# The feed-forward input transposed by DMA from SBUF to SBUF instead of on TensorE

### Which function is being tuned?

```python
t = _to_tokens(x)                                     # 1024 x 512
t = t + _L1_attn_ref(_ln_t(t), g, wq, wk, wv, wo)     # linear attention, ends in Y @ wo.T
t = t + _L1_ffn_ref(_ln_t(t), weight, bias)           # the feed-forward product

def _L1_ffn_ref(x, weight, bias):
    weight_bin = jnp.sign(weight - jnp.mean(weight))
    scale_gamma = jnp.mean(jnp.abs(weight))
    y = jnp.dot(x, weight_bin * scale_gamma) + bias
    return jnp.round(jnp.clip(y, -1.0, 1.0) * 7.0) / 7.0
```

### What was edited?

`to_zT`, `cT_hi` and `cT_lo` go. Each tile of `t_tok` is instead split before it is transposed: ScalarE casts the high half into `z_st` as soon as `t2(tt)` is done, GpSimd subtracts to get the low half beside it, and SyncE issues one transposing DMA of the tile's 128 x 1024 fp16 values from `z_st` (in the place of `V`) to `z_tr` (the same memory as `zTh` and `zTl`, which holds the scaled queries until the second `YF` is done). TensorE does all of `WO` and then all of `FF`, and each `FF(tt)` waits for the DMA of its own tile. GpSimd's powers for the variances move among the subtractions.

```diff
+        z_st = V[:].rearrange("p t e -> p (t e)")[:, 0:TT * 2 * C].rearrange("p (t c) -> p t c", c=2 * C)
+        z_tr = f16v(R2, 4 * T, 2 * CT * T).rearrange("p (k t) -> p k t", t=T)
...
 # SyncE
+            sp.wait_ge(yf_ok, 2 * CT)
+            for tt in range(TT):
+                sp.wait_ge(z_lo_ok, tt + 1)
+                sp.dma_start_transpose(z_tr[:, :, tt * P:(tt + 1) * P], z_st[:, tt, :]).then_inc(zT_in[tt], 16)
             for tt in range(F_SHARED):
...
 # TensorE
             def FF(tt):
-                if tt % 4 == 0:
-                    pe.wait_ge(zT_lo, tt + 1)
+                pe.wait_ge(t2_ok, tt + 1)
+                pe.wait_ge(zT_in[tt], 16)
                 dst, t = PS[:, BK[tt], :], slice(tt * P, (tt + 1) * P)
                 if tt == TT - 1:
+                    pe.wait_ge(f1_ok, 2)
...
-            for tt in range(3, 6):
+            for tt in range(3, TT):
                 WO(tt)
-            to_zT(0)
-            WO(6)
-            WO(7)
-            FF(0)
-            FF(1)
-            to_zT(1)
-            for tt in range(2, TT):
+            for tt in range(TT):
                 FF(tt)
...
 # ScalarE
-            t_var(0)
-            t_var(1)
+            def z_hi(tt):
+                act.wait_ge(t2_ok, tt + 1)
+                affine(z_st[:, tt, 0:C], t_tok[:, tt, :]).then_inc(z_hi_ok, 1)
+
+            for tt in range(2):
+                z_hi(tt)
+                t_var(tt)
             Y_hi(1)
-            for tt in range(2, 6):
+            for tt in range(2, TT):
+                z_hi(tt)
                 t_var(tt)
-            for hf in range(HF):
-                if hf == 1:
-                    t_var(6)
-                    t_var(7)
-                    f_over7(0)
-                for i in range(4 * hf, 4 * hf + 4):
-                    cT_hi(i, BK, zTh, zT_mm, zT_hi)
+            f_over7(0)
...
 # GpSimd
+            def z_low(tt):
+                pool.wait_ge(z_hi_ok, tt + 1)
+                nc.gpsimd.tensor_tensor(z_st[:, tt, C:2 * C], t_tok[:, tt, :], z_st[:, tt, 0:C], ALU.subtract).then_inc(z_lo_ok, 1)
...
+                if hf == 0:
+                    z_low(0)
+                    z_low(1)
+            for tt in range(2, 5):
+                z_low(tt)
+            power(az[:, 0:4], vz[:, 0:4], z_pow_in, 1, z_pow)
+            for tt in range(5, TT):
+                z_low(tt)
+            power(az[:, 4:8], vz[:, 4:8], z_pow_in, 2, z_pow)
...
 # VectorE
-            for i in range(4):
-                cT_lo(i, BK, zTl, zTh, zT_hi, zT_lo)
             t2(6)
...
             F(1)
-            for i in range(4, 8):
-                cT_lo(i, BK, zTl, zTh, zT_hi, zT_lo)
             z_scale(1)
```

More of the change, by code:

```diff
@@ L272, in build @@
         nm_ok, tss_ok = sem("nm_ok"), sem("tss_ok")
-        zT_mm, zT_hi, zT_lo, ff_mm, f1_ok, f7_ok, f2_ok, f_ok, f_ok_p = sem("zT_mm"), sem("zT_hi"), sem("zT_lo"), sem("ff_mm"), sem("f1_ok"), sem("f7_ok"), sem("f2_ok"), sem("f_ok"), sem("f_ok_p")
+        z_hi_ok, z_lo_ok, zT_in = sem("z_hi_ok"), sem("z_lo_ok"), [sem(f"zT_in{tt}") for tt in range(TT)]
+        ff_mm, f1_ok, f7_ok, f2_ok, f_ok, f_ok_p = sem("ff_mm"), sem("f1_ok"), sem("f7_ok"), sem("f2_ok"), sem("f_ok"), sem("f_ok_p")
         cs_mm, ws_ok = sem("cs_mm"), sem("ws_ok")
@@ L705, in _ @@
             RAW_LO(3, range(4))
[L707 to L714, removed]
             def PROJ(n):
@@ L791, in FF @@
                 for c in range(CT):
-                    if tt % 4 == 0:
-                        pe.wait_ge(zT_hi, tt + c + 1)
                     pe.matmul(dst, zTh[:, c, t], wsg[:, c, :], start=(c == 0), stop=False)
                 for c in range(CT):
-                    if tt % 4 == 0:
-                        pe.wait_ge(zT_lo, tt + c + 1)
                     ins = pe.matmul(dst, zTl[:, c, t], wsg[:, c, :], start=False, stop=(c == CT - 1))
@@ L1017, in bc_evac @@
                 affine(bc[:, hf, :], PS[:, 7, :], 1.0 / WS).then_inc(bc_ok, 1)
[L1019 to L1022, removed]
             def EXP(e):
@@ L1196, in _ @@
                     nc.gpsimd.tensor_tensor(Yl[:, q, half(hf)], Yf[:, hf, q, :], Yh[:, q, half(hf)], ALU.subtract).then_inc(yl_p, 1)
-            for hf in range(HF):
-                power(az[:, 4 * hf:4 * hf + 4], vz[:, 4 * hf:4 * hf + 4], z_pow_in, hf + 1, z_pow)
+                if hf == 0:
[7 more added lines that the diff above has]
+            power(az[:, 4:8], vz[:, 4:8], z_pow_in, 2, z_pow)
             for tt in range(F_SHARED):
@@ L1471, in aa_lo @@
                 vec.scalar_tensor_tensor(out=aal[:, a], in0=aa[:, a], scalar=WS, in1=aah[:, a], op0=ALU.mult, op1=ALU.subtract).then_inc(aal_ok, 1)
[L1473 to L1476, removed]
             for tt in range(4):
```

### What does the profiler show before the change?

How to read it: one execution, slowest core, us unless ns; L and a number is a source line. 1 busy time by engine, 2 the same in 40 slices (tenths; PEclk the granted TensorE clock), 3 DMA queues, 4 the chain that set the end, 5 groups by cost and what they waited for, 6 DMA issues and landing times.

```text
span 344.0 us, 7664 instructions; the slowest of 8 cores (338.7 to 344.0 us)
## 1 busy us (share of the span) xinstructions
PE 319.5 (93%) x3166; PEld 168.1 (49%) x3166; DVE 241.7 (70%) x403; ACT 237.1 (69%) x350; POOL 202.8 (59%) x117
## 2 busy tenths in 40 slices
PE   0299989999999999999999999999999999999992
PEld 0134434444355656665556666754565444445541
DVE  1699448859577767777777658705788867865695
ACT  1190457866979999999999987703576973656473
POOL 3069942998989999999999987700141000311155
PEclk9998899999999999999999999999999889989998
DMA  7956991000002020201000010000000000000014
GB/s 153 329 169 211 309 231 42 2 1 0 2 0 50 3 48 2 48 11 42 3 2 2 2 33 4 2 0 2 1 1 2 0 0 2 0 3 0 3 61 184
DMA packets 6259, 16.87 MB, mean 49 GB/s; under 512 B 1232, under 2 KB 2768, under 8 KB 5584
## 3 DMA queue, kind: packets, MB, share of 16 engines
q1 hardware_dynamic: 5648, 11.92, 12.7%
q10 hardware_dynamic: 576, 4.46, 3.9%
HBM read 11.10 MB, written 2.10 MB: 38 GB/s over the span
## 4 chain that ended last, share of the span: by engine, by line
PE 71%; ACT 13%; DVE 6%; DMA 5%; issue 4%; SPq 0%; DVEq 0%; ACTq 0%
PE PS L340 11%; PE PS L341 11%; PE PS L342 11%; PE PS L519 10%; ACT x_lo L950 4%; ACT RP L930 4%; PE PS L443 3%; PE PS L539 3%; DMA xn<-in_xT 3%; PE PS L541 3%; PE PS L391 3%; PE PS L543 3%; DMA R<-R 2%; ACT RP L944 2%; ACT PS L935 1%
## 5 line engine op out<-in xcount | busy, mean ns | idle before, releaser
L1301 DVE TENSOR_REDUCE mx<-PS 128x1 f32<-128x1024 f32 x64 | 77.8, 1221 | 33.3 <-PE PS L443 33.2
L1177 POOL TENSOR_TENSOR RP<-RP 128x768 f16<-128x768 f32 (+2 forms) x32 | 57.8, 1810 | 4.9 <-ACT RP L950 2.2
L519 PE MATMUL PS<-R 64*128 64x512 f16 x384 | 52.5, 377 | 1.8 <-DVE RP L1383 0.6
L539 PE MATMUL PS<-V,RP 128*128 128x65 f16 x384 | 39.0, 193 | 0.0
L541 PE MATMUL PS<-V,RP 128*128 128x64 f16 x384 | 38.9, 195 | 0.0
L543 PE MATMUL PS<-V,RP 128*128 128x65 f16 x384 | 38.8, 192 | 0.0
L539 PEld LDWEIGHTS PS<-V,RP 128*128 128x128 f16 x384 | 35.4, 96 | 3.9 <-issue 3.4
L541 PEld LDWEIGHTS PS<-V,RP 128*128 128x128 f16 x384 | 35.5, 97 | 0.1
L543 PEld LDWEIGHTS PS<-V,RP 128*128 128x128 f16 x384 | 35.6, 99 | 0.0
L834 ACT ACTIVATE R<-PS,cols 128x512 f16<-128x512 f32 x17 | 11.4, 688 | 30.9 <-PE PS L558 9.6
L1177 POOL TENSOR_TENSOR RP<-P32c,RP 128x1024 f16<-128x1024 f32 (+1 forms) x16 | 30.2, 1887 | 3.5 <-ACT RP L950 2.1
(11 more groups left out here) (250 smaller groups left out, 860.4 us busy)
## 6 DMA issues: line engine op xcount, KB each, us to landing
R<-in_w ACTq DMA_DIRECT2D x1, 2048.0 KB, 9.9
R<-R SPq DMA_DIRECT2D x8, 256.0 KB, 6.2
out<-R SPq DMA_DIRECT2D x7, 256.0 KB, 2.1
xn<-in_xT SPq DMA_DIRECT2D x3, 512.0 KB, 7.5
RP<-in_w_pairs SPq DMA_DIRECT2D x3, 512.0 KB, 12.0
RP<-in_w_v SPq DMA_DIRECT2D x1, 1024.0 KB, 11.3
R<-in_w_out ACTq DMA_DIRECT2D x1, 1024.0 KB, 14.3
R<-in_w_ffn ACTq DMA_DIRECT2D x1, 1024.0 KB, 18.5
```

What stands on the lines that cost most here:

```text
L519: ins = pe.matmul(PS[:, 2 * (g % 2) + i, :], keys, queries, start=n == 0, stop=n == 3)
L539: pe.matmul(dst, Ph[g % 4][:, a], V[:, kt, h * VW:h * VW + YW], start=(kt == 0 and q == 0), stop=False, skip_group_check=True)
L1177: nc.gpsimd.tensor_tensor(Pl[g % 4][:, cols], P32[g % 3][:, cols], Ph[g % 4][:, cols], ALU.subtract).then_inc(plo, 1)
L1301: vec.tensor_reduce(mx[:, h % 2, tt:tt + 1], PS[:, mx_bank(x):mx_bank(x) + 2, :], AX.XY, ALU.max).then_inc(mx_red, 1)
```

### What were the times without the change?

| | before |
|---|---|
| median of 3 runs | 343.18 us |
| the profiled execution's own time | 345.74 us |
| its span on the slowest core | 344.0 us |
| spans of the 8 cores | 338.7 to 344.0 us |
| TensorE busy | 319.5 us (93%) |
| VectorE busy | 241.7 us (70%) |
| ScalarE busy | 237.1 us (69%) |
| GpSimd busy | 202.8 us (59%) |
| mean granted TensorE clock, slowest core | 0.972 |
| chain that ended last, by engine | PE 71%, ACT 13%, DVE 6%, DMA 5% |

### What was predicted before the run?

TensorE was taken to bound the changing stage until 327.2 us, then VectorE. Removing two 1.75 us transpose groups ends VectorE 3.5 us sooner; a little lost to late tiles leaves 3.2 us, so 340.0 us, range 338.6 to 350.

### What happened to the run time?

Run time went down by 1.3%.

The changed kernel takes 338.90 us (median of 4 runs, 337.54 to 339.37), the kernel before 343.34 us (4 runs, 343.10 to 343.87): ratio 0.9868, 95% interval 0.9848 to 0.9889, that is 4.4 us or 1.3% less. 340.0 us was forecast, in a range of 338.6 to 350.

A forecast was written before the change was run, and what follows sets the result against it.

The forecast's parts named there:

- What bounds the stage: Changed stage: TensorE gapless until transposes end at 327.2 us, then VectorE's four low halves and six output tiles until 340.7.
- The size, 3.5 us: End of kernel: both transpose groups leave TensorE, 1.75 us each; VectorE's last part ends at 337.1 us, 3.5 us sooner.
- A little of the 3.5 us is likely lost to late first tiles.: First feed-forward tiles: late ones cost part of the 3.5 us, so 3.2 us less than before was expected.
- Can the transfers keep up?: Eight transposing DMAs of 256 KB on one queue, from 309.1 us, must have landed by 332.6; slower kernel 0.3.
- The limit: Transposing DMAs on one queue: with 309.1 us as the start, they may take 2.9 us each, one behind another.
- the rival, 6.2 us each one behind another: Transposing DMAs at SBUF-to-SBUF copy time: last lands at 358.7 us, kernel about 365 us; chance of slower 0.3.
- as fast as regular ones: Transposing DMAs: the skill's claim for trn2, which no run of before shows; a plain 256 KB store lands in 2.1 us.
- the store behind the last tile: End of kernel, behind VectorE's last part: the store was taken as unchanged.
- The range: Whole kernel: 338.6 to 350 us around 340.0; the long side is for transfers somewhat over 2.9 us each.

### Why was the forecast right, and what it missed?

The main cause of the 4.4 us is TensorE's time in a stretch in which it hardly rests. 32 transposing products left it, 3.5 us, and the end came 3.49 us sooner: from the start of VectorE's scaling of the second half of the tokens to VectorE's last instruction it is 33.46 us before and 29.97 us after, both at a granted clock of 1.00. With the products alone put back into the changed kernel, their results used by nobody, it was 33.46 us again, and the kernel was 3.3 us slower. A further 0.6 us came from an instruction fetch that no longer falls into the last store; idle waits alone, with no transpose moved, gave as much.

Point by point:

- **What bounds the stage.** The prediction named two things, the products on TensorE and the low halves that VectorE takes out of PSUM between them and the output tiles, and worked out the sum from TensorE alone. The sum was right. The prediction read the end of before as set by VectorE; by the trace, the halves and the output tiles behind them are a second chain, as long as TensorE's to within 0.2 us. Before, on core 4 with full clock, TensorE was through with its seventh feed-forward tile and began the eighth at 333.16 us, and VectorE took the seventh up at 333.36:

```profile
333.16 1.91 PE L787 MATMUL PS<-ffn_sign,R 128*128 128x320 f16 x16
333.36 0.76 DVE L1615 SCALAR_TENSOR_TENSOR PS<-PS,a,x_hi 128x512 f32<-128x512 f32 x1
```

  While the products are there the evictions cost nothing: the changed kernel with the products alone put back had the 33.46 us of before. With only a quarter of the products left and all the evictions kept, the stretch was 31.59 us, which is 1.87 us of the 3.49 gained, since the chain through the evictions then set the end. The change took both away. VectorE is close behind even so: after, it stood idle for only 0.24 us before the seventh tile.
- **The size, 3.5 us.** The two groups of products were put at 1.75 us each, 3.5 us together; 3.49 us were measured.
- **"A little of the 3.5 us is likely lost to late first tiles."** This step failed. No product waited for a transfer: the first tile's product started straight behind the output projection, at 317.33 us, some 7 us after its transfer had landed. The forecast of 3.2 us less should have been 3.5 by its own sum, and 4.4 were measured.
- **Can the transfers keep up?** This was the main risk named, and 3 chances in 10 were laid on a slower kernel. The limit was worked out as 2.9 us for each of the eight transfers. Kept full, the queue takes one every 1.38 us, at 190 to 200 GB/s; the rival, 6.2 us each one behind another as the copies from SBUF to SBUF landed, was far off. It took a time from issue to landing for a pace, though transfers in one queue overlap: these land 3.1 to 3.6 us after their issue, and 3.3 to 3.8 in the full queue. The limit was a little too wide, since the time until the last transfer has landed, about 2 us beyond its share of the queue, was left out: with every transfer issued twice, 2.76 us a tile, some products waited and the kernel was 1.15 us slower. The Trainium skill says (Advanced Engine Details and Errata, X-Bar Transpose) that such transfers are as fast as regular ones on trn2. The traces differ: 190 to 200 GB/s in the full queue against 380 to 410 for the plain stores to memory, so about half as fast. SyncE was busy issuing for 1.33 of the 1.38 us, so it is open whether the issuing or the moving sets this. It is still twice the pace that was needed.
- **What was not forecast: the tail.** From VectorE's last instruction to the end of the span it is 3.3 to 3.7 us before and 2.7 to 2.9 after, with the same last store. Before, an 8 KB instruction fetch sits in one DMA engine among the packets of the last store, and for the last 0.5 us only about a sixteenth of the rate is left, one engine's worth. The prediction took the store behind the last tile for unchanged, and this step failed too: its work is unchanged, its company isn't. Adding 16 idle waits to each of ScalarE, VectorE and GpSimd in the kernel before, and nothing else, took the fetch out of the last store, brought the tail to 2.7 to 2.8 us on all cores, and made the kernel 0.6 us faster (ratio 0.998, 0.9962 to 0.9998).
- **The range.** Its short end was 338.6 us, and 338.90 were measured. No term stood for the tail, so that the range held with the tail's 0.6 us and the unexplained rest in it was partly luck; the stretch alone would have given 339.85 us.

Together 3.49 and 0.6 are 4.1 us. On a chip where the slowest cores of both kernels had a clock of 0.91 the medians were just 4.1 us apart (359.60 and 355.49). The other 0.3 us of the first pair lies within its interval of 3.8 to 5.2 us and isn't explained. The granted clock is not it: the profiled execution of before shows 0.97 in the mean and 0.81 in part of the stage, but 13 other runs of that kernel had 0.987 to 0.999 on all cores and a median of 343.35 us, that of the first pair. The clock does go with the distance of 7.3 us between the two profiled spans, and with TensorE's 9.5 us less of busy time. The kernel before with 16 idle waits added to SyncE alone, as fast as before, had a clock of 0.987 on its slowest core, and there the span was 341.6 us and TensorE busy for 313.6, only 4.9 and 3.6 us more than after.

### What carries over to other kernels?

Where TensorE has no gap up to the end, a product taken from it shortens the kernel by its own time, until the next chain sets the end. Find that chain first, and see whether the change takes it away too. When work moves to a DMA queue, ask separately for its pace in a full queue and for the time from issue to landing: the pace sets how many fit, the landing time how long ahead of its use the last must be issued. And judge a small change by a stretch at equal clock between two events that both traces have, not by the spans.

### What did the runs show of the hardware?

- A transposing DMA of 128 x 1024 fp16 values from SBUF to SBUF: 1.23 to 1.36 us of SyncE to issue, 3.1 to 3.6 us from issue to landing, one every 1.38 us in a full queue. The eight of them put 8448 packets on the queue for 2.10 MB, some 250 bytes each (14096 packets after, 5648 before), where a plain store of 256 KB is 144 packets; whether that has to do with the pace was not tried. The Trainium skill gives 1309 ns for one 128 x 128 block by DMA (VectorE: DVE Perf Modes, The three transpose paths); here the eight blocks of one transfer together took 1.38 us of a full queue, about the figure for one, so it can't be multiplied by the blocks.
- In all 24 core traces with an 8 KB instruction fetch in the last store, over three kernels, the tail was 3.26 to 3.72 us; in all 40 without one, over four kernels, it was 2.66 to 2.95. Where the fetch falls changed with 16 idle waits on each of ScalarE, VectorE and GpSimd, and not with 16 on SyncE. The Trainium skill says (Runtime: NRT & Kernel Launch, Instruction fetch mechanics) that sequencers fetch code through DMA queues of their own, the cost mostly hidden. The traces show fetches on queues of their own (q8 and q14), and at the very end of a kernel a cost that isn't hidden.
- On VectorE the scaling of 128x4 values took 1.05 and 1.12 us in the changed kernel, in place of 0.22 before. Both times GpSimd was at work on a 128x512 tile; before, it was idle. It cost nothing here, since TensorE set the pace; what holds it up was not tried.
